# A gated graph network on one core: the last frame's order, with part of its sum moved to TensorE

## The chip, the core and the metric

The kernel runs on one core of a Trainium2 chip. The metric is the device time of one execution in microseconds, 737.8 us as the median of three runs before the change (737.57 to 737.83). TensorE (PE in the rows) does matrix products and transposes into PSUM; VectorE (DVE), ScalarE (ACT) and GpSimd (POOL) do work on elements; SyncE (SP) issues the DMAs. The engines run beside each other and wait for one another by semaphores.

## The reference

The input x has 64 graphs of 128 nodes with 256 features; `adj` is one 128x128 matrix. Three steps of a gated update, a residual sum, and a normalisation over the features:

```python
h = x
for _ in range(3):
    a = adj @ h                                   # for each graph
    av = concat([a, a], axis=-1)                  # both matrices are adj
    z = sigmoid(av @ w3.T + w3_b + h @ u3.T + u3_b)
    r = sigmoid(av @ w4.T + w4_b + h @ u3.T + u3_b)
    v = tanh(av @ w5.T + w5_b + (r * h) @ u5.T + u5_b)
    h = (1 - z) * h + z * v                       # = h + z * (v - h)
s = x + h
y = (s - mean(s)) / sqrt(var(s) + 1e-5)           # over the 256 features
```

## The kernel before, in words

Four graphs make a group of 512 rows (`ROWS`), so there are 16 groups; four groups (`SLOTS`) go through a round together, and there are four rounds. One step of one group is a *frame*: twelve in a round, frame j working on slot j % 4. The loop over rounds is written so that frames of neighbouring groups overlap on TensorE; its tail, frames 10 and 11 of the last round and the output of the last groups, is written out by hand behind the loop. The order of work on each engine is the order in which the code issues it; nothing else plans it.

h and x lie with features on partitions (`hT`, `xT`: two chunks c of 128 features by 512 rows). Every f32 product is three products of a high and a low part (L417 to L419), so each gate takes 12 matmuls of 128x512: the U product, gate r, gate z and the value's a part (`value`), and the candidate (U5 times r*h, added on the value in `ps_v`). For each frame ScalarE takes the sigmoids and the tanh out of PSUM and casts the high parts (`aT_hi`, `hT_hi`, `rh_hi`); VectorE makes the low parts (`aT_lo`, `hT_lo`, `rh_lo`), r*h, v - h (`dz`), times z, plus h.

In the last step of a group the sum with x is made at once: `xT` holds x + h of the step before, and h is that plus dz. The normalisation needs nodes on partitions. For groups 0 and 1 of a round the new h goes through a block transpose on VectorE (L795, `hb`), to DRAM and back in four moves (SP's `park_h` and `move_h`), into `hn`. For the last two groups TensorE transposes it into PSUM (`output`, L597, into `ps_a`; `last_output`, L605, two batches into `ps_g` and two into `ps_v`). VectorE takes the statistics (BN_STATS and BN_AGGR for each of the four batches), GpSimd makes from them the variance plus eps, minus the mean, 1/std by a power of -1/2, and a shift, -mean/std (L1014 to L1050); ScalarE scales with the two (L667, L765, L772), and SP stores y.

The order in the tail before the change: VectorE in frame 10 does r*h, `hT_lo` of frame 11, `rh_lo`, the block transpose of frame 9's h, `aT_lo`, then the statistics of group 0. TensorE does the U product of frame 11, candidate of 10, gate r and value of 11, the transposes of group 2, candidate and gate z of 11, and the transposes of group 3. Group 1's statistics (L783 at 722.0 us) come behind those of group 2, its scaling on ScalarE behind everything but the last group. The last group's z comes as one chunk of 512 rows and then one in two halves; h is made for each on VectorE (L987, L990).

## Time and profile before

| what | value |
|---|---|
| median of three runs | 737.8 us |
| the profiled execution | 737.75 us |
| its span, first to last instruction | 735.9 us |
| TensorE busy | 725.3 us |
| VectorE busy | 634.5 us |
| ScalarE busy | 421.1 us |
| GpSimd busy | 28.6 us |
| mean granted clock of TensorE | 0.995 of full speed |

The busy times are of the profiled execution; they overlap, since the engines work beside each other. Times in the rows further down count from the start of the span. A timeline row is one instruction or some like ones in a run: its start, how long it lasted, engine, line, operation, what it writes and reads. Neighbouring instructions of one engine overlap by some hundredths of a microsecond in these rows, so the distance from one start to the next is what an instruction costs in a run.

### The profile page before, as it was taken

To read this page: it belongs to the slowest core of one execution; us is meant where nothing else is said; L and a number is where in the kernel's file an instruction comes from. 1 tells how busy PE (TensorE), PEld (TensorE's weight loads), DVE (VectorE), ACT (ScalarE), POOL (GpSimd) and SP (SyncE) were. 2 spreads that over 40 slices of the span, in tenths; PEclk is the share of its full clock that TensorE was granted. 3 is DMA by queue.
4 is the path that set the end of the run, shared out by engine and by line. 5 is a ranking of instruction groups with operands and counts; after the bars stand their busy time and mean duration, and the time that the engine had idled before them with its cause. 6 is when DMAs were issued, how large, how long until landed. Compare 5 with 4: busy or idle time off the path is not lost.

```text
span 735.9 us, 9643 instructions
## 1 busy us (share of the span) xinstructions
PE 725.3 (99%) x3218; PEld 600.8 (82%) x3218; DVE 634.5 (86%) x926; ACT 421.1 (57%) x648; POOL 28.6 (4%) x73
## 2 busy tenths in 40 slices
PE   8999999999999999999999999999999999999995
PEld 7888888888888888888888888888888888888884
DVE  6788898889989888898999888899899987998886
ACT  5645655465666554565657654555467664655456
POOL 0000000000001000000010000000010000000003
PEclk9999999999999999999999999999999999999998
DMA  9145454446666545545566545643566654443442
GB/s 342 62 144 167 138 182 143 144 143 193 197 238 191 183 143 172 167 134 156 200 208 219 186 135 174 188 142 115 171 218 209 218 181 138 147 142 117 148 136 115
DMA packets 74472, 124.14 MB, mean 169 GB/s; under 512 B 8400, under 2 KB 55632, under 8 KB 74448
## 3 DMA queue, kind: packets, MB, share of 16 engines
q1 hardware_dynamic: 74304, 123.31, 51.2%
q10 hardware_dynamic: 144, 0.52, 0.2%
q8 instruction: 13, 0.21, 0.1%
q14 instruction: 11, 0.09, 0.0%
HBM read 67.18 MB, written 56.62 MB: 168 GB/s over the span
## 4 chain that ended last, share of the span: by engine, by line
PE 98%; DMA 1%; DVE 0%; issue 0%; ACT 0%; POOL 0%; SPq 0%; POOLq 0%; DVEq 0%; ACTq 0%
PE ps_g L419 17%; PE ps_g L417 17%; PE ps_g L418 17%; PE ps_v L417 12%; PE ps_v L419 12%; PE ps_v L418 12%; PE ps_a L419 3%; PE ps_a L417 3%; PE ps_a L418 3%; PE ps_g L509 1%; DMA xT<-in_x_cols 1%; PE ps_v L509 0%; PE ps_a L437 0%; PE ps_a L597 0%; DVE dz L987 0%
## 5 line engine op out<-in xcount | busy, mean ns | idle before, releaser
L659 ACT ACTIVATE ps_v<-ps_v,bias 128x512 f32<-128x512 f32 x96 | 63.6, 662 | 183.9 <-PE ps_v L419 183.9
L417 PE MATMUL ps_g<-aT_hi,wt_lo 128*128 128x512 f32 x376 | 146.3, 389 | 0.0
L418 PE MATMUL ps_g<-aT_lo,wt_hi 128*128 128x512 f32 x376 | 146.3, 389 | 0.0
L419 PE MATMUL ps_g<-aT_hi,wt_hi 128*128 128x512 f32 x376 | 146.3, 389 | 0.0
L695 ACT ACTIVATE z<-ps_g,bias 128x512 f32<-128x512 f32 x94 | 64.8, 690 | 94.0 <-PE ps_g L419 93.4
L812 DVE TENSOR_TENSOR aT_lo<-aT,aT_hi 128x1024 fp32r<-128x1024 f32 x46 | 56.4, 1226 | 33.1 <-ACT aT_hi L634 33.1
L418 PEld LDWEIGHTS ps_g<-aT_lo,wt_hi 128*128 128x128 f32 x376 | 70.6, 188 | 14.7
L419 PEld LDWEIGHTS ps_g<-aT_hi,wt_hi 128*128 128x128 f32 x376 | 70.6, 188 | 14.7
L417 PEld LDWEIGHTS ps_g<-aT_hi,wt_lo 128*128 128x128 f32 x376 | 70.6, 188 | 14.6
L802 DVE STREAM_TRANSPOSE ab<-ps_a 128x1024 f32<-128x1024 f32 x46 | 57.5, 1249 | 22.9 <-PE ps_a L419 21.8
L417 PE MATMUL ps_v<-rh_hi,wt_lo 128*128 128x512 f32 x192 | 74.8, 389 | 0.0
L418 PE MATMUL ps_v<-rh_lo,wt_hi 128*128 128x512 f32 x192 | 74.7, 389 | 0.0
L419 PE MATMUL ps_v<-rh_hi,wt_hi 128*128 128x512 f32 x192 | 74.7, 389 | 0.0
L679 ACT ACTIVATE r_sb<-ps_g,bias 128x512 f32<-128x512 f32 x94 | 64.9, 690 | 16.5 <-PE ps_g L419 16.3
L417 PE MATMUL ps_g<-hT_hi,wt_lo 128*128 128x512 f32 x188 | 73.2, 389 | 0.0
L418 PE MATMUL ps_g<-hT_lo,wt_hi 128*128 128x512 f32 x188 | 73.1, 389 | 0.0
L419 PE MATMUL ps_g<-hT_hi,wt_hi 128*128 128x512 f32 x188 | 73.1, 389 | 0.0
L419 PE MATMUL ps_v<-aT_hi,wt_hi 128*128 128x512 f32 x188 | 73.1, 389 | 0.0
L417 PE MATMUL ps_v<-aT_hi,wt_lo 128*128 128x512 f32 x188 | 73.1, 389 | 0.0
L418 PE MATMUL ps_v<-aT_lo,wt_hi 128*128 128x512 f32 x188 | 73.1, 389 | 0.0
L834 DVE TENSOR_TENSOR dz<-dz,z 128x512 f32<-128x512 f32 x94 | 64.8, 689 | 1.6
L854 DVE TENSOR_TENSOR rh_lo<-rh,rh_hi 128x512 fp32r<-128x512 f32 x96 | 61.9, 685 | 0.2
(105 smaller groups left out, 1231.1 us busy)
## 6 DMA issues: line engine op xcount, KB each, us to landing
turned_a<-ab SPq DMA_DIRECT2D x46, 512.0 KB, 3.7
aT<-turned_a SPq DMA_DIRECT2D x184, 128.0 KB, 3.0
turned_h<-hb SPq DMA_DIRECT2D x46, 512.0 KB, 2.6
hn<-turned_h SPq DMA_DIRECT2D x184, 128.0 KB, 3.0
xT<-in_x_cols SPq DMA_DIRECT2D x15, 512.0 KB, 5.1
out<-y SPq DMA_DIRECT2D x15, 512.0 KB, 3.5
x_in<-in_x_rows SPq DMA_DIRECT2D x14, 512.0 KB, 4.9
wide<-in_w_t SPq DMA_DIRECT2D x3, 512.0 KB, 6.1
```

The costliest lines, as they stand in the source:

```text
L417: nc.tensor.matmul(dst, lhs_lo, rhs_hi, start=first, stop=False, skip_group_check=True)
L418: nc.tensor.matmul(dst, lhs_hi, rhs_lo, start=False, stop=False, skip_group_check=True)
L419: return nc.tensor.matmul(dst, lhs_hi, rhs_hi, start=False, stop=last, skip_group_check=True)
L509: return nc.tensor.matmul(dst[:, oc, :], w[k][:, kc, oc * P:(oc + 1) * P], state[:, kc, :], start=start, stop=stop, skip_group_check=True)
L659: nc.scalar.activation(ps_v[:, oc, :], ps_v[:, oc, :], ACT.Tanh, bias=bias[:, BV, oc:oc + 1]).then_inc(v_ready, 1)
L679: nc.scalar.activation(r_sb[:, oc, :], ps_g[j % 2][:, oc, :], ACT.Sigmoid, bias=bias[:, BR, oc:oc + 1]).then_inc(r_ready, 1)
L695: nc.scalar.activation(z[j % 2][:, oc, :], ps_g[j % 2][:, oc, :], ACT.Sigmoid, bias=bias[:, BZ, oc:oc + 1]).then_inc(z_ready, 1)
L802: nc.vector.transpose(ab[:, :, :].rearrange("p q x -> p (q x)"), ps_a[:, :, :].rearrange("p k x -> p (k x)")).then_inc(ab_ready, 1)
L812: nc.vector.tensor_tensor(quads_first(aT_lo), by_block(aT), f32(quads_first(aT_hi)), ALU.subtract).then_inc(a_lo_ready, 2)
L834: nc.vector.tensor_tensor(dz[:, c, :], dz[:, c, :], z[j % 2][:, c, :], ALU.mult).then_inc(zd_ready, 1)
L854: nc.vector.tensor_tensor(rh_lo[:, c, :], rh[:, c, :], f32(rh_hi[:, c, :]), ALU.subtract).then_inc(rh_lo_ready, 1)
```

## The change

Only the tail is changed; the loop's instructions stay in their order. In words:

- VectorE in frame 10: the block transpose of frame 9 goes ahead of `rh_lo`, `rh_lo` ahead of `hT_lo`, the statistics of group 0 ahead of `aT_lo`.
- TensorE: candidate of 10 ahead of the U product of 11; the transposes of group 2 ahead of `value`. Gate z of frame 11 is issued whole behind the last candidate, as before, on semaphores of its own.
- VectorE in frame 11: group 1's statistics stand around the first r*h; group 2's come after `rh_lo`, all four batches first and then the four aggregations. v - h is made as one chunk and two halves, and VectorE scales one batch of group 2.
- z is taken in four halves. For the first two batches VectorE adds x + h as before and TensorE transposes the sum. For the other two TensorE adds: it multiplies `xT` by the identity into `ps_v`, and later dz by the identity on top of it (`last_part`), so VectorE makes no sum for these rows.
- ScalarE scales group 0 between r's sigmoids and casts, group 1 ahead of the last tanh, and group 2 (three batches) behind the sigmoids of z. SP's stores and GpSimd's chain take group 1 ahead of group 2.
- For the last group GpSimd makes no shift. ScalarE takes two of its batches in two steps, minus the mean (`centre`) and then times 1/std (`scale_centred`); VectorE takes the other two in one operation.

On VectorE in frame 10 and the start of frame 11, this stood before (names with digits are buffers: `hT3` is slot 3's h, `hn0` group 0's rows back from DRAM, `hb1` the turned blocks of frame 9):

```order
L849 TENSOR_TENSOR rh<-r_sb,hT2 128x512 [waits r_ready] x2
L860 TENSOR_TENSOR hT_lo<-hT3,hT_hi 128x512 [waits hT_hi_ready] x2
L854 TENSOR_TENSOR rh_lo<-rh,rh_hi 128x512 [waits rh_hi_ready] x2
L795 STREAM_TRANSPOSE hb1<-hT1 128x1024 [waits moved3,h_ready]
L812 TENSOR_TENSOR aT_lo<-aT,aT_hi 128x4x8x32 [waits a_hi_ready]
L783 BN_STATS stats0<-hn0 128x6 [waits moved0]
L783 BN_STATS stats0<-hn0 128x6 x3
L787 BN_AGGR meanvar0<-stats0 128x2 [waits stats_ready0]
L787 BN_AGGR meanvar0<-stats0 128x2 x3
L829 TENSOR_TENSOR dz<-ps_v,hT2 128x512 [waits v_ready]
```

And this stands there now, line numbers being those of the changed kernel:

```order
L895 TENSOR_TENSOR rh<-r_sb,hT2 128x512 [waits r_ready] x2
L841 STREAM_TRANSPOSE hb1<-hT1 128x1024 [waits moved3,h_ready]
L900 TENSOR_TENSOR rh_lo<-rh,rh_hi 128x512 [waits rh_hi_ready] x2
L906 TENSOR_TENSOR hT_lo<-hT3,hT_hi 128x512 [waits hT_hi_ready] x2
L829 BN_STATS stats0<-hn0 128x6 [waits moved0]
L829 BN_STATS stats0<-hn0 128x6 x3
L833 BN_AGGR meanvar0<-stats0 128x2 [waits stats_ready0]
L833 BN_AGGR meanvar0<-stats0 128x2 x3
L858 TENSOR_TENSOR aT_lo<-aT,aT_hi 128x4x8x32 [waits a_hi_ready]
L875 TENSOR_TENSOR dz<-ps_v,hT2 128x512 [waits v_ready]
```

The transpose took the place of the `hT_lo` pair, and `aT_lo` is now the last ahead of frame 10's v - h. Next on VectorE, behind frame 10's new h, stood r*h of frame 11, `rh_lo`, and then group 2 and group 1 (`moved1` is the semaphore of the four moves that bring group 1's rows from DRAM):

```order
L849 TENSOR_TENSOR rh<-r_sb,hT3 128x512 [waits r_ready] x2
L854 TENSOR_TENSOR rh_lo<-rh,rh_hi 128x512 [waits rh_hi_ready] x2
L966 BN_STATS stats2<-ps_a 128x6 [waits y_transposed]
L966 BN_STATS stats2<-ps_a 128x6
L969 BN_AGGR meanvar2<-stats2 128x2 [waits stats_ready2]
L969 BN_AGGR meanvar2<-stats2 128x2
L966 BN_STATS stats2<-ps_a 128x6 [waits y_transposed]
L966 BN_STATS stats2<-ps_a 128x6
L969 BN_AGGR meanvar2<-stats2 128x2 [waits stats_ready2]
L969 BN_AGGR meanvar2<-stats2 128x2
L783 BN_STATS stats1<-hn1 128x6 [waits moved1]
```

Now group 1 comes first, so a wait for the moves stands ahead of r*h:

```order
L1014 BN_STATS stats1<-hn1 128x6 [waits moved1]
L1014 BN_STATS stats1<-hn1 128x6 x2
L895 TENSOR_TENSOR rh<-r_sb,hT3 128x512 [waits r_ready]
L1014 BN_STATS stats1<-hn1 128x6
L1018 BN_AGGR meanvar1<-stats1 128x2 [waits stats_ready1]
L1018 BN_AGGR meanvar1<-stats1 128x2 x3
L895 TENSOR_TENSOR rh<-r_sb,hT3 128x512 [waits r_ready]
L900 TENSOR_TENSOR rh_lo<-rh,rh_hi 128x512 [waits rh_hi_ready] x2
L1024 BN_STATS stats2<-ps_a 128x6 [waits y_transposed]
```

What moved is group 1's eight instructions, from behind group 2's to around r*h. The last place is TensorE's end, the transposes of the last group, before:

```order
L605 MATMUL ps_g0<-ident,hT3 128x128 [waits tail_h,d_ready,z_ready]
L605 MATMUL ps_g0<-ident,hT3 128x128
L605 MATMUL ps_v<-ident,hT3 128x128 x2
L605 MATMUL ps_g0<-ident,hT3 128x128 [waits tail_h]
L605 MATMUL ps_g0<-ident,hT3 128x128
L605 MATMUL ps_v<-ident,hT3 128x128 [waits tail_h]
L605 MATMUL ps_v<-ident,hT3 128x128
```

and now (L607 are transposes, L615 products with the identity):

```order
L607 MATMUL ps_g0<-ident,hT3 128x128 [waits tail_h,z_ready]
L607 MATMUL ps_g0<-ident,hT3 128x128
L615 MATMUL ps_v<-ident,xT3 128x128 [waits xh_ready3,d_ready]
L615 MATMUL ps_v<-ident,xT3 128x128
L607 MATMUL ps_g0<-ident,hT3 128x128 [waits tail_h]
L607 MATMUL ps_g0<-ident,hT3 128x128
L615 MATMUL ps_v<-ident,xT3 128x128 x2
L615 MATMUL ps_v<-ident,dz 128x128 [waits tail_zd]
L615 MATMUL ps_v<-ident,dz 128x128
L615 MATMUL ps_v<-ident,dz 128x128 [waits tail_zd]
L615 MATMUL ps_v<-ident,dz 128x128
```

Four transposes of the second two batches became eight products. The diff, cut to its core:

```diff
 # SyncE
-            for q in (0, 2, 1):
+            for q in (0, 1, 2):
                 store(last, q)
...
 # TensorE
+            candidate(last, FR - 2)
             update_product(last, FR - 1, True)
-            candidate(last, FR - 2)
-            second_half(last, FR - 1, True)
+            gate_r(last, FR - 1)
...
+            def last_part(source, c, start):
+
+                for b in range(HB, GB):
+                    done = nc.tensor.matmul(y_bank(SLOTS - 1, b)[:, c * P:(c + 1) * P],
+                                            source[:, c, b * N:(b + 1) * N], ident[:, :],
+                                            start=start and c == 0, stop=not start and c == C - 1,
+                                            skip_group_check=True)
...
+            value(last, FR - 1, True)
             candidate(last, FR - 1)
-            gate_z(last, FR - 1)
+            pe.wait_ge(r_ready, C * frames(last, FR - 1))
+            for oc in range(C):
+                dense(ps_g[1], W3, oc, aT_hi, aT_lo, False, True).then_inc(tail_zpre, 1)
             pe.wait_ge(z_ready, C * frames(last, FR - 2))
...
+            for c in range(C):
+                pe.wait_ge(tail_h, c + 1)
+                last_output(c)
+                if c == 0:
+                    pe.wait_ge(d_ready, C * frames(last, FR - 1))
+                    pe.wait_ge(xh_ready[SLOTS - 1], last + 1)
+                last_part(xT[SLOTS - 1], c, True)
+            for c in range(C):
+                pe.wait_ge(tail_zd, C * c + 2)
+                last_part(dz, c, False)
...
 # ScalarE
             tanh_v(last, j - 1)
             for oc in range(C):
+                scale(0, oc)
                 act.wait_ge(rpre_ready, C * frames(last, j) - 1 + oc)
...
+            scale(0, 2)
             for oc in range(C):
                 act.wait_ge(rh_ready, C * frames(last, j) - 1 + oc)
                 nc.scalar.copy(rh_hi[:, oc, :], rh[:, oc, :]).then_inc(rh_hi_ready, 1)
-            normalise(last, 0)
-            tanh_v(last, j)
...
+            scale(0, 3)
             for b in range(GB):
...
+                scale(1, b)
+            last_tanh(j, 0)
+            last_tanh(j, 1)
+
+            for oc in range(C):
+                act.wait_ge(tail_zpre, oc + 1)
+                for hf in range(2):
+                    rows = slice(hf * HALF, (hf + 1) * HALF)
+                    nc.scalar.activation(z[1][:, oc, rows], ps_g[1][:, oc, rows], ACT.Sigmoid,
+                                         bias=bias[:, BZ, oc:oc + 1]).then_inc(tail_z, 1)
...
+            for b in range(1, GB):
+                scale(2, b)
...
+            def centre(b):
+                act.wait_ge(neg_mean_ready[q], last + 1 + b // HB)
+                nc.scalar.activation(y_tail[:, b, :], y_bank(q, b), ACT.Identity,
+                                     bias=neg_mean[q][:, b:b + 1]).then_inc(tail_centred[b // HB], 1)
+
+            def scale_centred(b):
+                act.wait_ge(rstd_ready[q], last + 1 + b // HB)
+                act.wait_ge(tail_centred[b // HB], 1)
+                nc.scalar.activation(y_tail[:, b, :], y_tail[:, b, :], ACT.Identity,
+                                     scale=rstd[q][:, b:b + 1]).then_inc(tail_normed[b], 1)
+
+            centre(0)
+            scale_centred(0)
+            centre(2)
+            scale_centred(2)
...
 # VectorE
+            minus_h(0, slice(0, ROWS), d_ready)
...
+            nc.vector.tensor_scalar(y[0][:, 0, :], y_bank(q, 0), meanvar[q][:, 0, 0:1], rstd[q][:, 0:1],
+                                    ALU.subtract, ALU.mult).then_inc(normed[q], 1)
+            minus_h(1, slice(0, HALF), tail_d)
...
+            last_times_z(0, 0)
+            minus_h(1, slice(HALF, ROWS), d_ready)
+            last_times_z(0, 1)
+            add_base(0)
...
+            last_times_z(1, 0)
+            add_base(1)
...
+            last_times_z(1, 1)
...
 # GpSimd, the last group
-                pool.wait_ge(rstd_ready[q], last + hf + 1)
-                pool.wait_ge(neg_mean_ready[q], last + hf + 1)
-                nc.gpsimd.tensor_tensor(shift[q][:, part], neg_mean[q][:, part], rstd[q][:, part],
-                                        ALU.mult).then_inc(shift_ready[q], 1)
```

`last_times_z(c, hf)` and `add_base(c)` are the old multiply and add on one half of the rows, `add_base` on the first half only. `minus_h` is v - h on a slice of rows.

## Rows read from the trace of the kernel before

**Rows 1.** Page, busy us by engine (share of the span), instructions.

```profile
PE 725.3 (99%) x3218; PEld 600.8 (82%) x3218; DVE 634.5 (86%) x926; ACT 421.1 (57%) x648; POOL 28.6 (4%) x73
```

**Rows 2.** Timeline of TensorE's end: start us, us, engine, line, operation, tiles, count.

```profile
719.27 1.03 PE L597 MATMUL ps_a<-ident,hT 128*128 128x128 f32 x8
720.07 0.47 PE L417 MATMUL ps_v<-rh_hi,wt_lo 128*128 128x512 f32 x1
...
725.39 0.39 PE L419 MATMUL ps_g<-aT_hi,wt_hi 128*128 128x512 f32 x1
...
727.72 0.44 PE L605 MATMUL ps_g<-ident,hT 128*128 128x128 f32 x2 [0.28 <-DVE hT L990]
```

**Rows 3.** Timeline of VectorE in frames 10 and 11.

```profile
706.07 1.29 DVE L854 TENSOR_TENSOR rh_lo<-rh,rh_hi 128x512 fp32r<-128x512 f32 x2
707.27 1.24 DVE L795 STREAM_TRANSPOSE hb<-hT 128x1024 f32<-128x1024 f32 x1
710.32 1.23 DVE L812 TENSOR_TENSOR aT_lo<-aT,aT_hi 128x1024 fp32r<-128x1024 f32 x1 [1.81 <-ACT aT_hi L634]
711.46 1.40 DVE L783 BATCH_NORM_STATS2 stats<-hn 128x6 f32<-128x256 f32 x4
...
713.36 0.69 DVE L829 TENSOR_TENSOR dz<-ps_v,hT 128x512 f32<-128x512 f32 x1
...
717.26 1.28 DVE L849 TENSOR_TENSOR rh<-r_sb,hT 128x512 f32<-128x512 f32 x2
...
726.78 0.43 DVE L987 TENSOR_TENSOR dz<-dz,z 128x256 f32<-128x256 f32 x1
...
728.04 0.42 DVE L990 TENSOR_TENSOR hT<-dz,xT 128x256 f32<-128x256 f32 x1
728.38 0.76 DVE L966 BATCH_NORM_STATS2 stats<-ps_g 128x6 f32<-128x256 f32 x2
...
729.53 0.75 DVE L966 BATCH_NORM_STATS2 stats<-ps_v 128x6 f32<-128x256 f32 x2
...
731.60 0.54 DVE L1002 TENSOR_SCALAR y_tail<-ps_v,meanvar,rstd 128x256 f32<-128x256 f32 x1 [0.83 <-POOL rstd L1046]
```

**Rows 4.** Timeline of GpSimd, the last two operations.

```profile
730.85 0.71 POOL L1046 TENSOR_TENSOR rstd<-var_eps,neg_half 128x2 f32<-128x2 f32 x1
731.65 0.20 POOL L1050 TENSOR_TENSOR shift<-neg_mean,rstd 128x2 f32<-128x2 f32 x1
```

**Rows 5.** Timeline of ScalarE in frames 10 and 11.

```profile
709.17 1.04 ACT L634 CAST aT_hi<-aT 128x1024 fp32r<-128x1024 f32 x1
712.67 0.66 ACT L659 ACTIVATE ps_v<-ps_v,bias 128x512 f32<-128x512 f32 x1 [2.46 <-PE ps_v L419]
...
717.98 1.23 ACT L749 CAST rh_hi<-rh 128x512 fp32r<-128x512 f32 x2 [0.54 <-DVE rh L849]
...
725.81 0.84 ACT L755 ACTIVATE z<-ps_g,bias 128x256 f32<-128x256 f32 x2 [0.67 <-PE ps_g L419]
...
731.88 0.56 ACT L772 ACTIVATE y_tail<-ps_v,shift,rstd 128x256 f32<-128x256 f32 x1
```

**Rows 6.** SP's DMA issues by the timeline, then median us from issue to landing.

```profile
712.15 2.42 SPq L319 DMA_DIRECT2D hn<-turned_h x4
...
731.78 1.02 SPq L406 DMA_DIRECT2D out<-y_tail x2
...
hn<-turned_h SPq DMA_DIRECT2D x4, 128.0 KB, 3.0
out<-y_tail SPq DMA_DIRECT2D x2, 256.0 KB, 2.5
```

**Rows 7.** Timeline of TensorE near the start, plain f32 products of 128 columns.

```profile
4.57 2.39 PE L437 MATMUL ps_a<-adjT,y 128*128 128x128 f32 x16
...
18.43 1.95 PE L437 MATMUL ps_a<-adjT,y 128*128 128x128 f32 x16
```

**Rows 8.** Busy us by engine in 727 to 729 us, granted clock, DMA share, GB/s.

```profile
727.00:729.00 2.00, 1.31 (x8) 0.60 (x6) 1.93 (x6) 2.00 (x6) 0.00 (x0) 0.99 0.02 4
```

More of the change, by code:

```diff
@@ L600, in output, with last_output @@
                         done.then_inc(y_transposed, 1)
-            def last_output(c, hf):
-                for b in range(hf * HB, (hf + 1) * HB):
+            def last_output(c):
+                for b in range(HB):
                     done = nc.tensor.transpose(y_bank(SLOTS - 1, b)[:, c * P:(c + 1) * P],
@@ L607, in last_output @@
                 if c == C - 1:
+                    done.then_inc(y_transposed, 1)
+            def last_part(source, c, start):
[4 more added lines that the diff above has]
+                                            skip_group_check=True)
+                if c == C - 1 and not start:
                     done.then_inc(y_transposed, 1)
@@ L749, in _ @@
                 nc.scalar.copy(rh_hi[:, oc, :], rh[:, oc, :]).then_inc(rh_hi_ready, 1)
-            normalise(last, 0)
-            tanh_v(last, j)
-            def last_z(oc, rows):
-                act.wait_ge(zpre_ready, C * frames(last, j) - 1 + oc)
-                nc.scalar.activation(z[1][:, oc, rows], ps_g[1][:, oc, rows], ACT.Sigmoid,
-                                     bias=bias[:, BZ, oc:oc + 1]).then_inc(tail_z, 1)
-            last_z(0, slice(0, ROWS))
-            for hf in range(2):
-                last_z(1, slice(hf * HALF, (hf + 1) * HALF))
@@ L861, in h_low, with frame @@
                                         ALU.subtract).then_inc(hT_lo_ready, 1)
-            def frame(i, j, carry, following, second, first=False):
+            def frame(i, j, carry, following, second, first=False, final=False):
                 before = carry or j > 0
@@ L894, in frame @@
                     hn_low(*second)
-                if before and following:
+                if before and following and not final:
                     transpose_blocks(bi, bj, carry or bj >= 2)
+                if final:
+                    statistics(i, 0)
                 if following and not first:
                     a_low(*following)
+                if final:
+                    return
                 if j >= FR - 2:
@@ L948, in _ @@
             last = ROUNDS - 1
-            frame(last, FR - 2, True, (last, FR - 1), None)
+            frame(last, FR - 2, True, (last, FR - 1), None, final=True)
             j = FR - 1
@@ L956, in _, with row_stats, last_aggr, bank_stats @@
             new_h(last, j - 1, 1)
-            for c in range(C):
-                times_r(last, j, c)
-            rh_low(last, j, 0)
-            rh_low(last, j, 1)
-            def last_statistics(q, hf):
+            def row_stats(q, b):
+                nc.vector.bn_stats(stats[q][:, b, :], hn[q][:, :, :, b, :]).then_inc(stats_ready[q], 1)
+            def last_aggr(q, batches):
+                for b in batches:
+                    nc.vector.bn_aggr(meanvar[q][:, b, :], stats[q][:, b, :]).then_inc(meanvar_ready[q], 1)
+            def bank_stats(q, hf):
                 dve.wait_ge(y_transposed, 2 * (q - (SLOTS - 2)) + hf + 1)
@@ L966, in last_statistics, with bank_aggr @@
                     nc.vector.bn_stats(stats[q][:, b, :], y_bank(q, b)).then_inc(stats_ready[q], 1)
+            def bank_aggr(q, hf):
                 dve.wait_ge(stats_ready[q], GB * last + HB * (hf + 1))
-                for b in range(hf * HB, (hf + 1) * HB):
-                    nc.vector.bn_aggr(meanvar[q][:, b, :], stats[q][:, b, :]).then_inc(meanvar_ready[q], 1)
-            def last_var_eps(q, hf):
+                last_aggr(q, range(hf * HB, (hf + 1) * HB))
+            dve.wait_ge(moved[1], moves(last, FR - SLOTS + 1))
@@ new lines, in _, with minus_h @@
+            for b in range(GB - 1):
+                row_stats(1, b)
+            times_r(last, j, 0)
+            row_stats(1, GB - 1)
+            dve.wait_ge(stats_ready[1], GB * ROUNDS)
+            last_aggr(1, range(GB))
+            times_r(last, j, 1)
+            rh_low(last, j, 0)
+            rh_low(last, j, 1)
+            for hf in range(2):
+                bank_stats(SLOTS - 2, hf)
+            for hf in range(2):
+                bank_aggr(SLOTS - 2, hf)
+            def minus_h(c, rows, done):
+                dve.wait_ge(v_ready, C * frames(last, j) - 1 + c)
+                nc.vector.tensor_tensor(dz[:, c, rows], ps_v[:, c, rows], hT[SLOTS - 1][:, c, rows],
+                                        ALU.subtract).then_inc(done, 1)
@@ L973, in last_var_eps @@
+            minus_h(1, slice(HALF, ROWS), d_ready)
+            last_times_z(0, 1)
+            add_base(0)
+            dve.wait_ge(tail_d, 1)
+            last_times_z(1, 0)
+            add_base(1)
+            dve.wait_ge(d_ready, C * frames(last, j))
+            last_times_z(1, 1)
+            q = SLOTS - 1
+            for hf in range(2):
                 part = slice(hf * HB, (hf + 1) * HB)
+                bank_stats(q, hf)
+                bank_aggr(q, hf)
                 dve.wait_ge(meanvar_ready[q], GB * last + HB * (hf + 1))
```

101 lines of the change are left out of this document (49 added, 52 removed).

## The prediction, made before the changed kernel was timed

> **What bounds the kernel now.** First the busy times of the page [rows 1]: TensorE works 725.3 of 735.9 us, so for nearly the whole span the time is its matmuls. The change touches nothing in the loop; all of it lies behind frame 10 of the last round. So I read TensorE's timeline there next [rows 2]: it runs without a gap, 23 steps of a 128x512 matmul from 720.07 to 725.39, 0.23 us each, until the last one of the z gate is done at 725.8. From there to 735.9 it has eight short transposes only. Those ten microseconds are a chain over five engines, and each engine's own timeline shows a link of it. VectorE [rows 3] makes the last h in pieces (from 726.78 to 728.46) and then takes statistics of the first two batches at 728.38 and of the other two at 729.53. GpSimd [rows 4] raises the second half's variance to -1/2 at 730.85 and multiplies by the mean at 731.65. ScalarE [rows 5] is let go at 731.88 by that product. SP issues the last two stores from 731.78 on, and they land 2.5 us after their issue [rows 6].
>
> The profiled execution took 737.75 us, its span 735.9: 1.85 lie around it. It stands 0.05 below the median of 737.8; the sum is made on 737.75 and the 0.05 added at the end.
>
> **Before the end of z: TensorE must not stall.** The 72 big matmuls and eight transposes of the last frame are the same before and after, in another order, so 725.8 stays if every wait is met in time. Three are to be checked.
>
> The candidate of frame 10 now goes ahead of the U product, 12 x 0.23 = 2.75 us earlier: counted back 48 matmuls (candidate, U, r, value) from 719.27, at about 708.3. It needs rh_lo, which VectorE starts at 706.07 and has by 707.36 [rows 3]; the block transpose moves ahead of it into the place of the hT_lo pair, which is as long, so rh_lo stays where it is. That is 0.9 of cover; if it were lost, TensorE would stall by the excess.
>
> The earlier candidate lets the tanh of frame 10 start at 712.67 - 2.75 = 709.9, in truth about 710.1, behind the cast that holds ScalarE until 710.21 [rows 5]. VectorE reaches its use so: from 707.27, the hT_lo pair (as the rh_lo pair, 706.07 to 707.27: 1.20), statistics of group 0 with their aggregation (711.46 to 713.36: 1.90), aT_lo (710.32 to 711.46: 1.14), together 4.24, gives 711.51. Before it was 713.36: the transpose's 1.24 stood there, and a wait of 1.81 ahead of aT_lo. So everything from there, and h of frame 10, is 1.85 us earlier; h ends at 715.4 in place of 717.26.
>
> Into this room the change puts the statistics of group 1 (another 1.90) between and ahead of the two r*h products. r*h is then done at 715.4 + 1.90 + 1.28 = 718.6, against 718.54 before; cast 0.62 and rh_lo 0.69 follow, 720.05. TensorE, with the eight transposes now ahead of the value product, comes to the last candidate at 720.07 as before [rows 2]. The wait is met within some 0.1 us: I charge **+0.1** (bounds 0 to +0.4, if ScalarE's interleaved scalings each hold a cast by half of their 0.6). Covered: store 0 goes earlier, and the scalings of group 1 stand before the tanh on ScalarE; they hold it to about 722.2 (rh's second cast done at 719.3, five scalings of some 0.56), half a microsecond past the first candidate chunk, while the sigmoid that comes next waits for TensorE until 720.1 + 18 x 0.23 = 724.3 anyway.
>
> **After z.** z's second chunk comes at 725.9. By now VectorE has subtracted h, multiplied and added the first half of chunk 0. It multiplies the first half of chunk 1 at 726.5 (ScalarE 0.47 for a half, 0.1 to be seen) and adds by 727.4 (0.43 and 0.42, as at 726.78 and 728.04 [rows 3]). TensorE's two transposes take 0.44 as at 727.72 [rows 2]: ready at about 727.95. Before, they were ready at 728.16, and VectorE was held by the second half's addition (728.04, 0.42) until 728.38. That addition is gone from VectorE. The statistics start at 728.0: **-0.38**. (Bounds -0.1 to -0.5: at 726.78 the first half's multiply started only 0.1 after the *second* half of z, though it needs the first; should that repeat, most of the gain goes.)
>
> The other half of the rows is now six TensorE products behind those transposes (x's second chunk, then dz's two). A plain f32 product with the identity is not a transpose: the code issues 8 at a time at L437, and the trace has 16 records each time, the second time in 1.95 us [rows 7], so two of 0.12 for each product, 0.24. From 727.45: two transposes 0.2, six products 1.46: ready at 729.1. VectorE wants them at 728.0 + 1.15 (728.38 to 729.53) = 729.15. A tie; I take 729.2, **-0.33** against 729.53. Bounds: with 0.12 for a product nothing changes, VectorE decides; with the rate of the start (16 in 2.39, 0.30 for a product) they are ready at 729.45, and this step's gain is nearly lost. The granted clock is 0.99 of 2.4 GHz at 727 to 729, behind a microsecond with little work for TensorE [rows 8], so the row at 18.43 is the nearer.
>
> The Trainium skill ("FP8 and Floating Point Precision", TensorE Precision Notes) has true FP32 as four passes through the array. Rows 7 show two records for each product, not four; by four of 0.12 the six would take 2.9 us, as an estimate from that page, and the total would be that of the second rival below.
>
> **The end.** GpSimd's multiplication falls away: before, the power ended at 731.56 and ScalarE started at 731.88; VectorE, which needs only the power, had started at 731.60. Taking the mean off (0.56) hides beside the power (0.71), so both engines start 0.04 behind it: **-0.28**. Bounds -0.35 to -0.2: a scaling of a y row from SBUF that lies in one piece is not shown; nearest are 0.56 from PSUM and 0.62 for a cast of twice the columns from SBUF [rows 5], so 0.56. Stores 0 and 1 are issued long before, store 2 at 728.2 (the last sigmoid done at 726.7, three scalings of 0.5), so the two last stores share the DMA engines with less. They landed in 2.5 as it was; I count nothing (bounds 0 to -0.3).
>
> Sum: of the two first terms only the later half counts: -0.33 - 0.28 = -0.61, in which the +0.1 already lies. 737.75 - 0.61 + 0.05 = **737.2 us**, own range 736.9 to 737.45.
>
> **Rivals.**
> *The order's cost eats the gain* (737.45 to 738.0). VectorE now stands at group 1's statistics, ahead of r*h, until its h has come back from DRAM. Before, the turned blocks were ready at 708.51, and the fourth move was issued by 714.57 and took about 3 us: some 9 us [rows 6]. From 706.1 that is 715.2, and VectorE arrives at 715.4. Each microsecond of delay passes through r*h and the candidate to the end; at 0.6 late the gain is gone. The same holds where the repeat of the late multiply takes the -0.33 and leaves the -0.28: 737.5.
> *TensorE's products are slow* (slower than before: 738.0 to 738.7). If a product costs 0.48, twice what rows 7 give, six end at 730.55, 1.35 late: 737.2 + 1.35 = 738.5. The change is slower than before above 0.34 for a product (0.61/6 + 0.24). Against it: two records and the clock of rows 8.
> *The stores were what was late* (736.5 to 736.9). With the last stores landing 0.3 sooner and the halves both at their good bounds. For it: up to three stores overlapped at the end; against it: y_tail's landings of 2.5 are shorter than the 3.0 of the 128 KB moves, which had no store beside them.
> *It does nothing*: no gain in the products and the subtraction done apart costs what the multiply did; within the first rival.
>
> **Numbers.** Forecast 0.55, eaten 0.25, slow products 0.1, stores 0.1. The range reaches from the stores' case to the edge of the slow one: 736.6 to 738.2. No change that a measurement can tell is 0.2% here, 1.5 us; all four cases but their far ends lie inside: faster 0.03, same 0.93, slower 0.04.
>
> **What would show it.** TensorE without a gap from 708 to 725.9, with the candidate at 720.1 to 720.3; frame 10's first v minus h at 711.5; statistics of group 3 at 728.0 and 729.2; each plain product as two records at 0.12; last scalings starting with the power's end, about 731.2; last store issued about 731.85 in place of 732.47. Wrong would be: an idle VectorE ahead of group 1's statistics, TensorE waiting for rh_lo by more than 0.4, or statistics of the last half waiting for TensorE.

## The result, and the profile after

The changed kernel takes 736.97 us (median of 22 runs, 736.46 to 737.36), the kernel before 737.9 in as many runs beside it: ratio 0.9986, 95% interval 0.9981 to 0.9992. The profiled execution took 736.74 us, its span 734.7. So 0.9 us are gone, where the prediction had 0.6; what each came from is read from the traces below. The page first, busy time by engine as in [rows 1]:

```profile
PE 726.7 (99%) x3230; PEld 602.8 (82%) x3230; DVE 634.2 (86%) x929; ACT 420.8 (57%) x649; POOL 30.3 (4%) x71
```

Nothing here tells of a gain: TensorE has 12 records more (eight products for four transposes), GpSimd two instructions less. The gain is in the order of the last microseconds. TensorE's timeline of that end, beside [rows 2]:

```profile
720.13 0.39 PE L419 MATMUL ps_v<-rh_hi,wt_lo 128*128 128x512 f32 x1
...
725.35 0.39 PE L421 MATMUL ps_g<-aT_hi,wt_hi 128*128 128x512 f32 x1
...
727.29 0.44 PE L607 MATMUL ps_g<-ident,hT 128*128 128x128 f32 x2
727.56 0.61 PE L615 MATMUL ps_v<-ident,xT 128*128 128x128 f32 x4
728.01 1.06 PE L615 MATMUL ps_v<-ident,dz 128*128 128x128 f32 x8
```

The last z matmul starts at 725.35, against 725.39 before: the new order left TensorE as late as it was, and no stall came in. (The start varies between executions, as told below; the medians less the column "all" of the table say the same, 725.54 before and 725.58 now.) Behind it the six products for the last half are 12 records, two for each, from 727.56 on. VectorE, beside [rows 3]:

```profile
711.42 0.68 DVE L875 TENSOR_TENSOR dz<-ps_v,hT 128x512 f32<-128x512 f32 x1
...
715.27 1.07 DVE L1014 BATCH_NORM_STATS2 stats<-hn 128x6 f32<-128x256 f32 x3
...
726.35 0.42 DVE L1053 TENSOR_TENSOR dz<-dz,z 128x256 f32<-128x256 f32 x1
726.81 0.42 DVE L1059 TENSOR_TENSOR hT<-dz,xT 128x256 f32<-128x256 f32 x1
727.15 0.42 DVE L1053 TENSOR_TENSOR dz<-dz,z 128x256 f32<-128x256 f32 x1
727.76 0.76 DVE L1024 BATCH_NORM_STATS2 stats<-ps_g 128x6 f32<-128x256 f32 x2 [0.20 <-PE ps_g L607]
...
729.10 0.76 DVE L1024 BATCH_NORM_STATS2 stats<-ps_v 128x6 f32<-128x256 f32 x2
...
731.18 0.54 DVE L1089 TENSOR_SCALAR y_tail<-ps_v,meanvar,rstd 128x256 f32<-128x256 f32 x1 [0.39 <-POOL rstd L1132]
```

Frame 10's v - h stands at 711.42 (713.36 before), group 1's statistics start at 715.27 with no wait for their rows, and the statistics of the last group at 727.76 and 729.10 (728.38 and 729.53 before). GpSimd's last operation, ScalarE's last and SP's last issues answer to [rows 4], [rows 5] and [rows 6]; a fence of the timeline for each:

```profile
730.43 0.71 POOL L1132 TENSOR_TENSOR rstd<-var_eps,neg_half 128x2 f32<-128x2 f32 x1
```

```profile
731.18 0.51 ACT L814 ACTIVATE y_tail<-y_tail,rstd 128x256 f32<-128x256 f32 x1 [0.21 <-POOL rstd L1132]
```

```profile
730.87 1.26 SPq L408 DMA_DIRECT2D out<-y_tail  x2
```

Both scalings now start together, 0.04 behind the power. Up to the last issue of a store the gain is about what was forecast. The rest lies behind it: the DMA view of the last five microseconds gives these stores 2.0 us from issue to landing, in place of the 2.5 of [rows 6].

```profile
out<-y_tail SPq DMA_DIRECT2D x2, 256.0 KB, 2.0
```

**How the ends are compared.** Between executions the start of the last z matmul varies by more than a microsecond (725.35 and 726.75 in the changed kernel alone), but what follows it repeats within some hundredths in the same kernel. So everything here counts from that start. "Around the span" is the profiled time less the span; "all" is from that start to the profiled time's end. The span is given to 0.1, so the columns "span's end" and "around the span" are good to 0.05; "all" is good to 0.01. Times in us:

| kernel | statistics, 1st and 2nd half | last scaling | 2nd y_tail issue | span's end | last landing took | around the span | all | median (runs) |
|---|---|---|---|---|---|---|---|---|
| before | 2.99, 4.14 | 6.49 | 7.08 | 10.51 | 2.6 | 1.85 | 12.36 | 737.9 (22) |
| changed | 2.41, 3.75 | 5.83 | 6.45 | 9.35 | 2.0 | 2.04 | 11.39 | 736.97 (22) |
| before, again | 2.99, 4.15 | 6.49 | 7.08 | 10.56 | 2.6 | 1.80 | 12.36 | one run |
| changed, again | 2.42, 3.76 | 5.84 | 6.45 | 9.35 | 2.1 | 2.05 | 11.40 | 737.12 (11) |
| group 1's store late | 2.41, 3.76 | 5.84 | 6.45 | 9.40 | 2.1 | 2.02 | 11.42 | 737.09 (11) |
| before, without that store | 2.99, 4.14 | 6.49 | 7.08 | 10.48 | 2.6 | 1.86 | 12.34 | 737.96 (11) |
| shift back | 2.42, 3.75 | 6.11 | 6.70 | 9.59 | 2.1 | 1.81 | 11.40 | 737.01 (11) |
| VectorE adds | 2.92, 4.07 | 6.15 | 6.76 | 9.62 | 2.1 | 2.06 | 11.68 | 737.18 (11) |
| both undone | 2.91, 4.06 | 6.41 | 7.01 | 10.16 | 2.3 | 1.74 | 11.90 | 737.53 (11) |
| x's products early | 2.41, 3.57 | 5.65 | 6.26 | 9.12 | 2.1 | 2.06 | 11.18 | 736.6 (11) |
| transpose late | 2.42, 3.76 | 5.85 | 6.47 | 9.37 | 2.0 | 2.03 | 11.40 | 738.15 (10) |
| GpSimd held back | 3.10, 4.44 | 6.52 | 7.14 | 10.02 | 2.0 | 2.18 | 12.20 | one run |
| before, padded | 3.00, 4.15 | 6.50 | 7.08 | 9.89 | 2.0 | 1.82 | 11.71 | 743.88 (5) |
| early, padded | 2.43, 3.59 | 5.66 | 6.28 | 9.14 | 2.1 | 1.81 | 10.95 | 743.01 (5) |

From the first two rows: the path to the last issue gives 7.08 - 6.45 = 0.63, the landing 0.53 to 0.6, the time around the span takes 0.2 back; together 12.36 - 11.39 = 0.97, for 0.93 in the medians.

### The profile page after: what moved, and what is told of

It is laid out like the page before. It is cut to its first block, busy times and chain, and to the rows that moved or that the text cites. A ratio compares the mean times of both kernels' runs of the same rounds, so it can differ in the third digit from the quotient of the medians.

```text
span 734.7 us, 9671 instructions
## 1 busy us (share of the span) xinstructions
PE 726.7 (99%) x3230; PEld 602.8 (82%) x3230; DVE 634.2 (86%) x929; ACT 420.8 (57%) x649; POOL 30.3 (4%) x71
## 4 chain that ended last, share of the span: by engine, by line
PE 95%; DVE 3%; issue 1%; POOL 1%; ACT 0%; POOLq 0%; DVEq 0%
PE ps_g L419 17%; PE ps_g L421 17%; PE ps_g L420 17%; PE ps_v L421 11%; PE ps_v L419 11%; PE ps_v L420 11%; PE ps_a L421 3%; PE ps_a L419 3%; PE ps_a L420 3%; PE ps_g L511 1%; PE ps_a L439 1%; PE ps_g L550 0%; PE ps_v L511 0%; DVE dz L880 0%; ACT y L770 0%
```

## The experiments

My theory at first: the landing is shorter because group 1's store no longer lies beside the last two. The rivals: it is chance of one execution, or something else lies among the last packets.

**Group 1's store held until the end.** In the changed kernel SP takes that store last of the three, when the last group's 1/std is there.

```diff
-            for q in (0, 1, 2):
+            for q in (0, 2):
                 store(last, q)
+            sp.wait_ge(rstd_ready[SLOTS - 1], last + 1)
+            store(last, 1)
```

> The changed kernel, but group 1's store is issued only when the last group's first power is done (about 729.9 us), as late before the last two stores as it was in the kernel before. Theory (the two last stores landed later before because the 512 KB of group 1 was still on the DMA engines): the y_tail stores land in 2.4 to 2.6 us instead of 2.0, and the time is 0.4 to 0.6 us above the changed kernel's 736.97. Rival (the landing is a fixed time and the 2.5 against 2.0 is chance): landings stay at 2.0, time within 0.1 of the changed kernel.

Measured: 11.42 from the last z matmul to the end, against 11.39 and 11.40 in the changed kernel; the landings are 2.1 to 2.3. A whole store of 512 KB right ahead of the last ones costs some 0.03 us. The theory is shaken; the next one fells it.

**Group 1's store left out of the kernel before** (its rows of the output are not written).

```diff
-            for q in (0, 2, 1):
+            for q in (0, 2):
                 store(last, q)
...
-            sp.wait_ge(stored[1], DMA * (SLOTS // 2 * ROUNDS))
+            sp.wait_ge(stored[1], DMA * (SLOTS // 2 * ROUNDS - 1))
```

> The kernel before without the last store of group 1 (those rows of the output are not written). Theory: with nothing else on the DMA engines the y_tail stores land in 2.0 to 2.1, 9.95 to 10.05 us from the last z matmul to the end, time 0.5 below the kernel before. Rival (landing does not depend on that store): no difference in either.

Measured: the last landing still takes 2.6, the median is 737.96 against 737.98, ratio 1.0000 (0.9991 to 1.0009). With no third store there at all, nothing was won. The other store isn't the cause.

**Both kernels once more**, without an edit.

> The kernel before, profiled a second time. Theory (its last stores land late by their place behind group 1's store): second y_tail store 2.5 to 2.6 us, and 10.4 to 10.6 us from the start of the last z matmul to the end. Rival (single execution): 2.1 to 2.3, and 10.0 to 10.3.

> The changed kernel itself, beside the others. From the start of the last z matmul to the end of the span 9.35 us as in its first profile, both y_tail stores landing in 2.0; the median about 0.95 below the kernel before. If the landing is a matter of the single execution (rival), it lies anywhere from 2.0 to 2.6 here and in the next.

Measured: 2.6 and 2.1, every other column of the table within 0.05. The landing is a property of the kernel, not of one execution. What else moves bytes there? The DMA view of the kernel before, 731 to 736 us in 40 slices, and then what the queue of instruction loads did between 733.5 and 733.7:

```profile
GB/s 0 0 393 360 459 328 492 393 426 360 426 426 148 344 360 410 344 377 312 393 426 393 328 377 99 16 16 33 16 0 0 0 0 0 0 0 0 0 0 0
...
q14 instruction: 1, 0.01, 9.7%
```

The last store's bytes come at some 400 GB/s, and then at 16 to 33 for half a microsecond, as if one of the DMA engines were behind. Among its packets lies one load of 8 KB of instructions. In the changed kernel the same views, 730 to 735 us and 734.8 to 735.0:

```profile
GB/s 295 0 0 0 0 0 0 0 0 0 0 0 0 115 328 426 360 426 344 99 0 344 344 426 344 442 197 0 0 0 0 0 0 0 0 0 0 0 0 66
...
q14 instruction: 1, 0.01, 11.9%
```

No straggling end, and the load comes at 734.98, behind the span's end at 734.7. It came 8.2 behind the last z matmul in both executions of the kernel before and in its copy without the store, 9.6 in both of the changed one. One more load follows at 10.4 to 11.5 in every kernel without padding but the next one (9.9), always behind the span's end.

**The shift given back to GpSimd.** ScalarE scales its two batches in one step again.

```diff
-            centre(0)
-            scale_centred(0)
-            centre(2)
-            scale_centred(2)
+            for b in (0, 2):
+                act.wait_ge(shift_ready[q], last + 1 + b // HB)
+                nc.scalar.activation(y_tail[:, b, :], y_bank(q, b), ACT.Identity, bias=shift[q][:, b:b + 1],
+                                     scale=rstd[q][:, b:b + 1]).then_inc(tail_normed[b], 1)
...
 # GpSimd
+                pool.wait_ge(rstd_ready[q], last + hf + 1)
+                pool.wait_ge(neg_mean_ready[q], last + hf + 1)
+                nc.gpsimd.tensor_tensor(shift[q][:, part], neg_mean[q][:, part], rstd[q][:, part],
+                                        ALU.mult).then_inc(shift_ready[q], 1)
```

> The changed kernel, but the last group's mean is taken off with the shift again: GpSimd multiplies -mean by 1/std and ScalarE scales each of its two batches in one operation. Theory: the second power ends at the same time (731.14), ScalarE's last scaling starts 0.3 later at 731.5, the time is 0.3 us above the changed kernel. Rival (taking the mean off apart gains nothing, since ScalarE then does two passes): no difference.

Measured, the timeline of the two engines at the end (the power ends at 731.31 here):

```profile
731.39 0.20 POOL L1136 TENSOR_TENSOR shift<-neg_mean,rstd 128x2 f32<-128x2 f32 x1
731.62 0.56 ACT L819 ACTIVATE y_tail<-ps_v,shift,rstd 128x256 f32<-128x256 f32 x1 [0.78 <-POOL shift L1136]
```

The last scaling is 0.28 later (6.11 against 5.83), as the prediction's term has it, and the span's end 0.24. But the time is the same: 11.40 against 11.39 to the end, median 737.01. What the span won, the time around it lost. Here the load comes 7.3 behind the last z matmul, half a microsecond behind the second issue, when that store's bytes don't flow yet (in the changed kernel they start 0.8 behind it). So it lies neither under a store nor behind the end. In all fourteen profiled executions the time around the span is 1.74 to 1.86 with one instruction load behind the span's end, and 2.02 to 2.18 with two.

**VectorE adds for all rows again.** Four transposes and two additions in place of the eight products.

```diff
-                last_part(xT[SLOTS - 1], c, True)
-            for c in range(C):
-                pe.wait_ge(tail_zd, C * c + 2)
-                last_part(dz, c, False)
+            def last_turn(c):
+                for b in range(HB, GB):
+                    done = nc.tensor.transpose(y_bank(SLOTS - 1, b)[:, c * P:(c + 1) * P],
+                                               hT[SLOTS - 1][:, c, b * N:(b + 1) * N], ident[:, :])
...
+            pe.wait_ge(tail_h, 2)
+            last_turn(0)
+            pe.wait_ge(tail_h, 3)
+            last_output(1)
+            pe.wait_ge(tail_h, 4)
+            last_turn(1)
...
 # VectorE
             add_base(0)
+            add_base(0, 1)
...
             last_times_z(1, 1)
+            add_base(1, 1)
...
```

`add_base(c, 1)` adds on the second half of the rows.

> The changed kernel, but VectorE adds x + h for all rows, in halves, and TensorE transposes all four batches (no products with the identity). Theory: VectorE has 2 x 0.4 us more ahead of the first statistics; they start at 728.3 instead of 727.76 and the second at 729.45 instead of 729.10; the time is 0.35 us above the changed kernel. Rival (the twelve TensorE records behind the transposes cost what the additions did): second statistics within 0.1 of 729.10 and no difference in time.

Measured, the two statistics in VectorE's timeline; the last z matmul starts at 725.28 here:

```profile
728.20 0.76 DVE L1030 BATCH_NORM_STATS2 stats<-ps_g 128x6 f32<-128x256 f32 x2
...
729.35 0.75 DVE L1030 BATCH_NORM_STATS2 stats<-ps_v 128x6 f32<-128x256 f32 x2
```

That is 2.92 and 4.07 behind it, against 2.41 and 3.75: VectorE's two additions cost the first half 0.51 and the second 0.32, and 0.29 in all. Here the landing and the time around the span are those of the changed kernel, so the 0.29 arrives whole; the medians (737.18 against 736.97 and 737.12) can't show so little.

**Both undone**, the two edits above together. What is left is the new order alone.

> The changed kernel with both last parts undone: VectorE adds and TensorE transposes for all rows, and the shift is back on GpSimd; only the moved statistics, scalings and stores and the z in halves are left. Theory (the parts add up: 0.24 and 0.27 in the two single runs): 9.85 us from the last z matmul to the end, statistics at 2.92 and 4.07 behind it, last scaling at 6.45, time 0.5 above the changed kernel; y_tail still lands in 2.0, so 0.45 to 0.5 below the kernel before. Rival (the moves are worth nothing by themselves): time equal to the kernel before.

Measured: statistics at 2.91 and 4.06, 0.08 ahead of before; all to the end 11.90, 0.51 behind the changed kernel; median 737.53, ratio to before 0.9998 (0.9989 to 1.0007). So the order by itself gives 0.07 of path (7.08 to 7.01), and the parts add up there: 0.31 for the additions (6.76), 0.25 for the shift (6.70) and 0.07 make the 0.63; of the 0.46 between 12.36 and 11.90 the rest lies behind the last issue. The medians are 0.45 apart too, but the interval of the ratio takes in no change at all. The load lies at 7.8, 0.75 behind the second issue, where the bytes just begin (1.1 in the kernel before), and that store lands in 2.3, between the 2.0 and the 2.6.

**x's products ahead of the last transposes.** They need nothing of z, so TensorE can do them while it waits.

```diff
             pe.wait_ge(z_ready, C * frames(last, FR - 2))
+            pe.wait_ge(d_ready, C * frames(last, FR - 1))
+            pe.wait_ge(xh_ready[SLOTS - 1], last + 1)
+            for c in range(C):
+                last_part(xT[SLOTS - 1], c, True)
             for c in range(C):
                 pe.wait_ge(tail_h, c + 1)
                 last_output(c)
-                if c == 0:
-                    pe.wait_ge(d_ready, C * frames(last, FR - 1))
-                    pe.wait_ge(xh_ready[SLOTS - 1], last + 1)
-                last_part(xT[SLOTS - 1], c, True)
```

> The changed kernel, with TensorE's four products of x + h moved ahead of its first transposes of the last group, into the 0.83 us in which it waits. Theory (in the changed kernel the second statistics wait 0.18 us for TensorE, since six products stand behind the last transposes): products of dz done by 728.6, second statistics at 728.92 instead of 729.10, time 0.18 us below the changed kernel. Rival (VectorE sets the second statistics): they stay at 729.10 and so does the time; or the first transposes come late and the time rises by up to 0.2.

Measured, TensorE's and VectorE's timeline at the place (last z matmul at 726.08):

```profile
726.58 1.13 PE L615 MATMUL ps_v<-ident,xT 128*128 128x128 f32 x8
...
728.29 1.06 PE L615 MATMUL ps_v<-ident,dz 128*128 128x128 f32 x8
728.49 0.76 DVE L1024 BATCH_NORM_STATS2 stats<-ps_g 128x6 f32<-128x256 f32 x2 [0.19 <-PE ps_g L607]
...
729.65 0.76 DVE L1024 BATCH_NORM_STATS2 stats<-ps_v 128x6 f32<-128x256 f32 x2
```

The second statistics start 1.16 behind the first, in place of 1.34: 3.57 against 3.75. So in the changed kernel VectorE waited 0.18 us there for TensorE. All to the end 11.18, 0.21 less; median 736.6, ratio to before 0.9981 (0.9972 to 0.9990). This is the fastest of the kernels here; its distance to the changed one is shown by the trace, while the intervals of the two ratios overlap.

**Twelve small instructions more on GpSimd**, ahead of the last groups' chain, in the kernel before and in the last one. They clear a tile that nothing reads. If the load is GpSimd's code, it should move; if it belongs to another engine, it should stay.

```diff
+        unused = sb("unused", [P, 16])
...
+            for k in range(12):
+                nc.gpsimd.memset(unused[:, k:k + 1], 0.0)
```

> The kernel before with twelve tiny memsets into an unused tile on GpSimd, ahead of its work on the last groups, where it is idle; nothing else is changed. In the three profiles of the kernel before, one 8 KB load of instructions lies 8.2 us behind the start of the last z matmul, among the packets of the last store, which lands in 2.6. Theory (it is GpSimd's code, loaded when GpSimd comes to the end of a block; twelve instructions more bring that point forward, out of the stores): the stores land in 2.0 to 2.1, 10.0 us from the last z matmul to the end of the span, time 0.5 below the kernel before. Rival (another engine's code, or the load is harmless): landing 2.5 to 2.6, 10.5, same time.

> The changed kernel with x + h's four products ahead of the first transposes, and with the same twelve memsets on GpSimd. In the changed kernel the load lies behind the end of the span, and 2.05 us lie around the span instead of 1.8. Theory: 9.1 us from the last z matmul to the end, 1.8 around the span, time 0.45 below the changed kernel (736.6). Rival: 2.05 stays, time 0.2 below it.

Measured: the loads moved. They come at -1.4, 2.1 and 10.2 in the kernel before, and at -5.6, 1.1 and 9.5 in the other, so none lies under the last stores. The DMA view of the padded kernel before, 737 to 742 us, the same stretch behind the last z matmul as 731 to 736 above:

```profile
GB/s 0 0 295 426 328 426 459 393 426 360 459 360 262 295 344 393 377 344 410 361 393 377 410 360 132 0 0 0 0 0 0 0 0 0 0 0 0 66 0 0
```

The bytes flow as they did, group 1's store among them, and the half microsecond at 16 to 33 is gone. The chain up to the last issue is unchanged (7.08), and the last landing falls from 2.6 to 2.0, the column "all" from 12.36 to 11.71. In the other kernel the time around the span falls from 2.06 to 1.81, with one load left behind the end. Padded against padded, with the loads out of the way in both, the change with x's products early gives 11.71 - 10.95 = 0.76 to the end, and 7.08 - 6.28 = 0.80 on the path to the last issue: with the loads out of the way, what the path gains is about what the kernel gains.

The medians are another matter: both are some 6 us slower, and that lies ahead of the last frame. In 100 us of the loop 439 matmuls stand where 443 stood, 0.9% less, at the same granted clock of 1.00. Groups of lines between 200 and 600 us, with the mean ns of one matmul as the second number behind the first bar; the kernel before, and then padded:

```profile
L417 PE MATMUL ps_g<-aT_hi,wt_lo 128*128 128x512 f32 x212 | 82.5, 389 | 0.0
L418 PE MATMUL ps_g<-aT_lo,wt_hi 128*128 128x512 f32 x212 | 82.5, 389 | 0.0
L419 PE MATMUL ps_g<-aT_hi,wt_hi 128*128 128x512 f32 x212 | 82.5, 389 | 0.0
```

```profile
L419 PE MATMUL ps_g<-aT_lo,wt_hi 128*128 128x512 f32 x210 | 82.7, 394 | 0.0
L418 PE MATMUL ps_g<-aT_hi,wt_lo 128*128 128x512 f32 x210 | 82.3, 392 | 0.0
L420 PE MATMUL ps_g<-aT_hi,wt_hi 128*128 128x512 f32 x210 | 81.5, 388 | 0.0
```

The three products that belong together no longer take the same time, and 1174 ns in place of 1167. The twelve instructions run at 585.4 to 585.7 us, and 439 stand for 443 already between 100 and 200; what differs there is the tile of 64 bytes for each partition, behind which every tile laid out later is shifted. That the shift is the cause is argued, not shown: a pad without the tile was not tried.

**The block transpose late again**, behind `rh_lo` and `hT_lo`, so that group 1's rows set off later. This is the first rival's price.

```diff
                 if final:
-                    transpose_blocks(bi, bj, True)
                     rh_low(i, j, 0)
...
-                if before and following and not final:
+                if before and following:
                     transpose_blocks(bi, bj, carry or bj >= 2)
```

> The changed kernel, but the block transpose of frame 9's h comes behind hT_lo again, 2.35 us later, as in the kernel before. Theory (group 1's rows then come back from DRAM after VectorE has arrived at its statistics, ahead of r*h): VectorE waits 1.0 to 1.8 us for the moves, TensorE 0.6 to 1.4 for rh_lo, time 0.6 to 1.4 above the changed kernel. Rival (the moves land soon enough even so): no wait, same time.

Measured, VectorE's and TensorE's timeline:

```profile
717.08 1.08 DVE L1013 BATCH_NORM_STATS2 stats<-hn 128x6 f32<-128x256 f32 x3 [1.47 <-DMA hn<-turned_h]
```

```profile
721.62 0.47 PE L419 MATMUL ps_v<-rh_hi,wt_lo 128*128 128x512 f32 x1 [1.15 <-DVE rh_lo L900]
```

VectorE waits 1.47 us for the moves, TensorE then 1.15 for `rh_lo` ahead of the last candidate, and the median is 738.15: 1.0 to 1.2 above the changed kernel, a little above before. In the changed kernel the transpose starts 2.4 us earlier than before (704.82 for 707.27), and there is no wait. The moves took less than the prediction had: from the end of the transpose (707.59 + 1.24) to the end of the wait it is 8.25 here, where it counted some 9. By that the rows are back at 714.3 in the changed kernel, about 1 us ahead of VectorE's use at 715.27, in place of the forecast's 0.2. The rival's mechanism is real; its condition was not met.

**GpSimd held back until `rh_lo` is done.** In the changed kernel GpSimd's chain for group 1 lasts unexpectedly long; this asks whether VectorE's instructions beside it are the reason.

```diff
             for q in (0, 1, 2):
+                if q == 1:
+                    pool.wait_ge(rh_lo_ready, C * frames(last, FR - 1))
                 scale_and_shift(last, q, in_loop=False)
```

> The changed kernel, but GpSimd starts on group 1 only when rh_lo is done. In the changed kernel its operations of 0.24, 0.23 and 1.04 us on group 1 took 0.58, 0.77 and 1.44, while VectorE worked on two operands from SBUF. Theory (they wait for VectorE's instruction to end): 0.24, 0.23 and 1.04 here. As to the time: group 1's scaling comes 0.7 later, ahead of the last tanh on ScalarE, and VectorE's chain behind it has almost no slack, so 0.6 to 0.9 above the changed kernel. Rival (GpSimd's operations are slow there for a reason of their own): 0.58, 0.77 and 1.44 again.

GpSimd's timeline of the changed kernel (the first row is group 0's, the next three group 1's, the last three group 2's), and then group 1's held back:

```profile
710.37 1.22 POOL L1100 TENSOR_SCALAR var_eps<-meanvar 128x4 f32<-128x4 f32 x1 [129.64 <-DVE meanvar L833]
...
717.78 0.58 POOL L1100 TENSOR_SCALAR var_eps<-meanvar 128x4 f32<-128x4 f32 x1 [4.60 <-DVE meanvar L1018]
718.43 0.77 POOL L1102 TENSOR_SCALAR neg_mean<-meanvar 128x4 f32<-128x4 f32 x1
719.17 1.44 POOL L1105 TENSOR_TENSOR rstd<-var_eps,neg_half 128x4 f32<-128x4 f32 x1
...
721.42 0.24 POOL L1100 TENSOR_SCALAR var_eps<-meanvar 128x4 f32<-128x4 f32 x1 [0.53 <-DVE meanvar L1018]
721.74 0.23 POOL L1102 TENSOR_SCALAR neg_mean<-meanvar 128x4 f32<-128x4 f32 x1
721.93 1.04 POOL L1105 TENSOR_TENSOR rstd<-var_eps,neg_half 128x4 f32<-128x4 f32 x1
```

```profile
720.04 0.24 POOL L1100 TENSOR_SCALAR var_eps<-meanvar 128x4 f32<-128x4 f32 x1 [6.63 <-DVE rh_lo L900]
720.36 0.23 POOL L1102 TENSOR_SCALAR neg_mean<-meanvar 128x4 f32<-128x4 f32 x1
720.55 1.04 POOL L1105 TENSOR_TENSOR rstd<-var_eps,neg_half 128x4 f32<-128x4 f32 x1
```

The same three take 0.24, 0.23 and 1.04 once VectorE's `rh_lo` is done. Starting so late, they let ScalarE's last tanh go later, VectorE's first v - h of frame 11 starts 0.74 later, counted from the last z matmul, and the span's end comes 0.7 later. So the stretch is real, but waiting it out costs more than it.

## Why the prediction was right and where it missed

**Ahead of the end of z: right in the time, wrong in one covered link.** TensorE's last candidate is at 720.13 (forecast 720.1 to 720.3), frame 10's v - h at 711.42 (711.5), no wait ahead of group 1's statistics, the last z matmul unmoved. The charged 0.1 did not come. ScalarE's last tanh was to start by about 722.2, behind the scalings of group 1; it starts at 722.91, since those waited for GpSimd's chain, which the prediction gave no time of its own. The slack ahead of z covered it: z's sigmoid still waits 0.30 for TensorE.

```profile
720.92 2.08 ACT L770 ACTIVATE y<-hn,shift,rstd 128x256 f32<-128x256 f32 x4 [1.50 <-POOL shift L1109]
722.91 1.20 ACT L776 ACTIVATE ps_v<-ps_v,bias 128x512 f32<-128x512 f32 x2
724.41 0.84 ACT L799 ACTIVATE z<-ps_g,bias 128x256 f32<-128x256 f32 x2 [0.30 <-PE ps_g L421]
725.77 0.84 ACT L799 ACTIVATE z<-ps_g,bias 128x256 f32<-128x256 f32 x2 [0.52 <-PE ps_g L421]
```

**Statistics of the last group: right in what decides.** The first half's gain was 0.58 behind the last z matmul, where 0.38 was forecast: VectorE, with one addition less, met z's half in time: it multiplies at 726.35, before the second half of z is done (725.77 + 0.84), so the late multiply that the bounds allowed for did not repeat. It is worth nothing, since the second half is the later. That gained 0.39, forecast 0.33, or 0.43 without the charged 0.1. The forecast called the second half a tie between TensorE and VectorE; x's products early show that TensorE was the later by 0.18. The prediction named a wait there as a sign that it was wrong, and it was there, if small. A product was two records of about 0.11 us (the four of x's last chunk stand from 727.56 to 728.01, where the next begin), as [rows 7] had it, and the second rival, which needs 0.48 for a product, fell with it. The Trainium skill ("FP8 and Floating Point Precision", TensorE Precision Notes) has four passes for true FP32. The trace agrees in time: a product of 128 columns takes 0.22 us, as long as a step of 512 columns in the gates (0.23), so about four times as long for a column. The prediction's estimate from that page took each pass for a record of 0.12, and so came out twice too high.

**The shift: right on the path, not in the time.** The last scaling comes 0.28 later with the shift back, as forecast. But the time is the same with it and without it, and that is a step that the prediction didn't have: without the multiplication the instruction load lies behind the span's end, and what the span wins, the time around it loses. That the load is the reason is not shown by itself; it goes with the number of loads behind the end in all fourteen executions.

**The stores: the mis-sized term.** "They landed in 2.5 as it was; I count nothing (bounds 0 to -0.3)." They landed in 2.0, and the last one 0.5 to 0.6 earlier behind its issue, beyond the bound. With 0.2 of it lost again around the span, this term is about -0.34 net, and it is about all the difference between the 0.61 forecast and the 0.93 measured. The third rival had the place, not the mechanism: store 1 beside the last ones costs some 0.03, and leaving it out wins nothing. What lay there was one instruction load of 8 KB. That it slows the landing rests on the load's place and the landing in fourteen executions, and on the padded kernel before, where the load moved and 0.65 went with the chain and the other stores unchanged. That it is GpSimd's code is inferred: instructions put on GpSimd moved it, but those were there with a tile that moved other things too.

The sum up to the last issue was -0.61 by forecast and -0.63 by the trace, counted from the last z matmul. That they agree so closely is in part luck: the two terms came out some 0.04 smaller each than forecast, and the 0.1 charged for the order, which lies in the forecast's sum, was not paid. The median lies at the edge of the likeliest case's own range (736.9 to 737.45), because of the stores' term.

## What to carry to other kernels

Compare ends from a fixed event (here the last big matmul's start): the whole varied by a microsecond, the offsets by hundredths, and effects of 0.2 us became readable. When a last store lands late, look for an instruction load among its packets before blaming other stores, and reckon with an edit that changes the number of instructions moving such a load. Products that need nothing of the late operand go ahead of the wait for it: x's four cost 0.18 us behind it and nothing ahead of it.

## What was not expected of the hardware

- A load of 8 KB of instructions under the last store's packets went with 0.6 us of landing (2.6 against 2.0), at the beginning of its bytes with 0.3 (2.3); a second load behind the span's end went with 0.2 us around the span.
- GpSimd's operations on 128x4 elements lasted 0.58 to 1.22 us in place of 0.23 to 0.24 while VectorE ran an operation with two operands in SBUF: the one of 1.22 ends at 711.59, VectorE's `aT_lo` beside it at 711.50. The Trainium skill ("GPSIMD Engine Reference", section 1, Specifications) has SBUF interfaces shared with VectorE, with contention where VectorE's instruction has two SBUF inputs. The trace agrees: held back behind `rh_lo`, the same operations took 0.24 and 0.23, and while VectorE took statistics from PSUM or had one of its operands there, such an operation took 0.23 to 0.24.
- With a new tile of 64 bytes for each partition, matmuls of the same shape at the same granted clock took 388 to 394 ns in place of 389; the cause was not settled.
